# Moving the add, gate and residual of a mixture-of-experts block out of a last stage and into the expert tiles

## The chip, the cores and the metric

The kernel runs on one core of one Trainium2 chip. The metric is device time in microseconds (us) of one execution. The program is compiled for one core, and the other cores of the chip are idle.

## The reference, cut to what matters

The input is x, 2048 tokens of 256 values (8 batches of 256 tokens). All of it is fp32.

```
xn  = layernorm(x)
s   = attention(xn)           # 8 differential heads, causal, 128-wide q and k, 256-wide v, output projection
ffn = sum over the 2 chosen of 8 experts of  w_e * ( silu(xn Wg_e) * (xn Wu_e) ) Wd_e,  plus a bias
out = x + s * silu(ffn)
```

Each token has two experts, so its ffn row is the sum of two rows y, made at two different times. The gate silu needs both.

## The kernel before, in words

Every matmul is done as three fp16 matmuls (high by high, low by high, high by low; `three`, L696 to L700). The attention stage runs over 64 steps (8 batches by 8 heads). Beside it GpSimd sends each normalised token, through an indirect DMA, to its two slots in `xrow_dram`, sorted by expert (`dispatch`, L574). A row of `xrow_dram` is 512 fp16 values and two words: a row number for the result (L558; for empty slots L586) and the routing weight. `store_s` (L425) writes the attention output of a batch to `s_dram`, 256 KB each.

The expert stage runs over NS = 39 tiles of 128 slots. Each engine has its own unrolled loop (`tiles`, L372; a step is one tile), and in step i

- SyncE (SP) issues, in this order: the transposing load of tile i from `xrow_dram` into `xgT` (L474), the load of the two words into `xm` (L477), then for tile i-2 two DMA transposes of the hidden rows, high part (L488) and low part (L491), into `hT`;
- TensorE does gate and up of tile i (18 matmuls into GUP), then down of tile i-2 (17 matmuls into YP), which waits for `hT`;
- ScalarE does silu of tile i (L1103) and the fp16 copy (L1107);
- VectorE does gate times up (L1476), the low part (L1480, L1481), and for tile i-2 the weighing of the rows into `yy` (L1468);
- GpSimd scatters the weighed rows of tile i-2 to `y_dram` through an indirect DMA (L682), each row to its own place: a token's first expert in the first 2048 rows, its second in the next.

After the tiles comes a last stage on whole arrays in another token layout. SP loads x again (FX, L513), waits until all scatters have landed, and loads `y_dram` in 8 pieces of 512 KB (L518). Per piece VectorE adds the two rows (L1496), ScalarE takes silu (L1119), VectorE multiplies by s (L1501), GpSimd adds x (L693; the last piece on VectorE, L1514), and SP stores 256 KB of `out` (L521). The array of s for it (FS, 2 MB) is loaded from `s_dram` ahead of the first tile's work on SP (L509), behind the last expert weight load (L507) and ahead of the first hidden transposes (L488).

The order of the work on each engine is the order in which its block issues; the only ties between engines are the semaphores. SP's plain DMAs and its transposes share one hardware queue (q1 in the profile); GpSimd's DMAs go through the software queue (q0).

Of the kernel before, what the change touches and what calls it, by code (L numbers as in the profile page):

```python
# [8 lines left out]
I32 = mybir.dt.int32  # L9
# [32 lines left out]
ROW = 516  # L42
# [10 lines left out]
def build(nc, x, wqkv, qkb, vb, lam_in, sub, wo, outb, gw, wgu, wd, fbias, out):  # L53
    xrow_dram = nc.dram_tensor("xrow_dram", (SLOTS, ROW // 2), F32, kind="Internal").ap()
    y_dram = nc.dram_tensor("y_dram", (2 * T + NPAD * P, D), F32, kind="Internal").ap()
    xT_dram = nc.dram_tensor("xT_dram", (B * P, 4 * S), F16, kind="Internal").ap()
    s_dram = nc.dram_tensor("s_dram", (T, D), F32, kind="Internal").ap()

    with ExitStack() as ctx:
# [3 lines left out]
        def sem(name):  # L63
            return ctx.enter_context(nc.semaphore(name))
# [12 lines left out]
        FX = gu32[:, 0:4096].rearrange("p (t d) -> p t d", t=NT)  # L77
        FY = gu32[:, 4096:12288].rearrange("p (k t d) -> p k t d", k=2, t=NT)
# [47 lines left out]
        xm = view(8 * 2).rearrange("p (b w) -> p b w", b=8)  # L126
# [4 lines left out]
        FS = view(4096).rearrange("p (t d) -> p t d", t=NT)  # L131
# [201 lines left out]
        s_fin_x_in = sem("s_fin_x_in")  # L333
        s_fin_s_in = sem("s_fin_s_in")
        s_fin_y_in = [sem(f"s_fin_y_in{i}") for i in range(NT // 2)]
# [4 lines left out]
        s_fin_out = sem("s_fin_out")  # L340
# [31 lines left out]
        def tiles(eng, step, experts=None):  # L372

            if experts:
                experts(0, 6, 0)
            for j in range(6):
                step(0, j)
            with eng.Fori(0, N8) as u:
                if experts:
                    experts(u + NQ, 10, 4)  # L380
                for j in range(8):
                    step(u, j + 6)
            if experts:
                experts(NQ - 1, 6, 4)
            for j in range(NS - 6 - 8 * N8 + 2):
                step(N8, j + 6)
# [6 lines left out]
        def nth(u, j, lag, of):  # L393

            return u * (8 // of) + ((j - lag) // of + 1)
# [3 lines left out]
        def _(eng):  # L399
# [65 lines left out]
            def load(u, j):  # L465

                i, live = tile_of(u, j, 0)
                if not live:
                    return
                if pos(i - 3):  # L470
                    eng.wait_ge(s_gup, i - 3)
                rows = ds(i * P, P)
                eng.sem_inc(s_transpose_turn, 1)
                eng.dma_start_transpose(xgT[:, j % 4, :, :], xrow_dram[rows, 0:256].bitcast(F16)).then_inc(s_xgT_in[j % 4], 16)  # L474
                if pos(i - 7):
                    eng.wait_ge(s_y_out[j % 4], 16 * nth(u, j, 8, 4))
                eng.dma_start(xm[:, j % 8, :], xrow_dram[rows, 256:258]).then_inc(s_xm_in[j % 8], 16)  # L477
# [34 lines left out]
            eng.wait_ge(s_gup, NS)  # L512
            eng.dma_start(FX, x.rearrange("(p t) d -> p t d", p=P)).then_inc(s_fin_x_in, 16)  # L513
            for j in range(4):
                eng.wait_ge(s_y_out[j], 16 * ((NS + 3 - j) // 4))
            y2 = y_dram[0:2 * T, :].rearrange("(k p t) d -> p k t d", k=2, p=P)
            for b in range(NT // 2):
                eng.dma_start(FY[:, :, 2 * b:2 * b + 2, :], y2[:, :, 2 * b:2 * b + 2, :]).then_inc(s_fin_y_in[b], 16)  # L518
            for b in range(NT // 2):
                eng.wait_ge(s_fin_done, b + 1)  # L520
                eng.dma_start(out.rearrange("(p t) d -> p t d", p=P)[:, 2 * b:2 * b + 2, :], FX[:, 2 * b:2 * b + 2, :]).then_inc(s_fin_out, 16)  # L521
            eng.wait_ge(s_fin_out, 16 * (NT // 2))
# [3 lines left out]
        def _(eng):  # L526
# [31 lines left out]
            eng.iota(XROW[:, :, :, 256].bitcast(I32), pattern=[[P, NT], [T, 2]], base=0, channel_multiplier=1).then_inc(s_fields, 1)  # L558
# [22 lines left out]
            def pad_rows():  # L581

                eng.wait_ge(s_wqlo, NG - 1)
                eng.memset(PADR, 0.0).then_inc(s_pad_zero, 1)
                eng.wait_ge(s_pad_zero, 1)
                eng.iota(PADR[:, :, 256].bitcast(I32), pattern=[[P, NPAD]], base=2 * T, channel_multiplier=1).then_inc(s_pad_rows, 1)  # L586

            def dispatch_pads(k):

                eng.wait_ge(s_pad_slots, 1)  # L590
                eng.wait_ge(s_pad_rows, 1)
                eng.indirect_dma_start(xrow_dram, bass.IndirectOffsetOnAxis(ap=sp[:, k:k + 1].bitcast(U32), axis=0),
                                       PADR[:, k, :], None).then_inc(s_scat_out, 16)
# [78 lines left out]
            eng.wait_ge(s_fields, 3)  # L672
# [3 lines left out]
            def scatter(u, j):  # L676
# [5 lines left out]
                eng.indirect_dma_start(y_dram, bass.IndirectOffsetOnAxis(ap=xm[:, (j - 2) % 8, 0:1].bitcast(U32), axis=0),  # L682
                                       yy[:, (j - 2) % 4, :], None).then_inc(s_y_out[(j - 2) % 4], 16)

            tiles(eng, scatter)
            for j in range(4):
                eng.wait_ge(s_y_out[j], 16 * ((NS + 3 - j) // 4))

            eng.wait_ge(s_fin_x_in, 16)
            for b in range(NT // 2 - 1):  # L690
                t = slice(2 * b, 2 * b + 2)
                eng.wait_ge(s_fin_mul, b + 1)
                eng.tensor_tensor(FX[:, t, :], FX[:, t, :], FY[:, 1, t, :], ALU.add).then_inc(s_fin_done, 1)  # L693
# [234 lines left out]
        def _(eng):  # L928
# [169 lines left out]

            def tile(u, j):
                i, live = tile_of(u, j, 0)  # L1100
                if live:
                    eng.wait_ge(s_gup, i + 1)
                    act(sg[:, j % 2, :], GUP[:, j % 2, 0:FF], ACT.Silu, scale=1.0 / ES).then_inc(s_silu, 1)  # L1103
                    eng.wait_ge(s_hmul, i + 1)
                    if pos(i - 1):
                        eng.wait_ge(s_hT_in[j % 2], 32 * nth(u, j, 2, 2))
                    act(hr[:, j % 2, 0:FF], sg[:, j % 2, :], ACT.Copy).then_inc(s_hhi, 1)  # L1107
                if isinstance(i, int) and i == 0:
# [8 lines left out]
            for b in range(NT // 2):  # L1117
                eng.wait_ge(s_fin_add, b + 1)
                act(FY[:, 1, 2 * b:2 * b + 2, :], FY[:, 0, 2 * b:2 * b + 2, :], ACT.Silu).then_inc(s_fin_silu, 1)  # L1119
# [3 lines left out]
        def _(eng):  # L1123
# [346 lines left out]

            def tile(u, j):
                i, live = tile_of(u, j, 0)
                par = j % 2
                if live:
                    eng.wait_ge(s_silu, i + 1)
                    v.scalar_tensor_tensor(out=sg[:, par, :], in0=GUP[:, par, FF:GUW], scalar=HS / ES, in1=sg[:, par, :],  # L1476
                                           op0=ALU.mult, op1=ALU.mult).then_inc(s_hmul, 1)
                    eng.wait_ge(s_hhi, i + 1)
# [9 lines left out]
                weigh_rows(u, j)  # L1488

            tiles(eng, tile)  # L1490


            def before_gate(b):
                t = slice(2 * b, 2 * b + 2)
                eng.wait_ge(s_fin_y_in[b], 16)
                v.tensor_tensor(FY[:, 0, t, :], FY[:, 0, t, :], FY[:, 1, t, :], ALU.add).then_inc(s_fin_add, 1)  # L1496

            def after_gate(b):
                t = slice(2 * b, 2 * b + 2)
                eng.wait_ge(s_fin_silu, b + 1)  # L1500
                v.tensor_tensor(FY[:, 1, t, :], FS[:, t, :], FY[:, 1, t, :], ALU.mult).then_inc(s_fin_mul, 1)  # L1501

            eng.wait_ge(s_fin_s_in, 16)
            for b in range(NT // 2):
                before_gate(b)
                if b >= 1:
                    after_gate(b - 1)
            after_gate(NT // 2 - 1)

            t = slice(NT - 2, NT)  # L1510
            eng.wait_ge(s_fin_x_in, 16)
            eng.wait_ge(s_fin_mul, NT // 2)
            eng.wait_ge(s_fin_done, NT // 2 - 1)
            v.tensor_tensor(FX[:, t, :], FX[:, t, :], FY[:, 1, t, :], ALU.add).then_inc(s_fin_done, 1)  # L1514
# [38 lines left out]
```

## Time and profile before

| | |
|---|---|
| runs | 832.44, 834.79, 834.71 us; median 834.71 |
| the profiled execution, its time | 831.89 us |
| its span | 830.1 us |
| TensorE busy | 697.0 us (84%) |
| VectorE busy | 582.1 us (70%) |
| ScalarE busy | 466.2 us (56%) |
| GpSimd busy | 364.6 us (44%) |
| mean DMA throughput over the span | 89 GB/s |

"Busy" leaves out registers, branches, semaphores and the issue of DMAs on SP; an indirect DMA on GpSimd counts as busy while it is issued. "To landing" is the time from the start of a DMA's issue until its semaphore is complete. PEclk is the granted TensorE clock as a share of 2.4 GHz. Times in the trace count from the start of the span. The 1.8 us between span and time lie around it.

### The profile page before, as it was taken

How to read it: one execution, taken by the hardware profiler on the slowest of the kernel's cores; microseconds unless marked ns; L12 is line 12 of the kernel's file. 1: busy time of each engine (PE TensorE's matmuls, PEld its weight loads, DVE VectorE, ACT ScalarE, POOL GpSimd, SP SyncE). 2: the span in 40 equal slices, each digit the busy share in tenths (PEclk: the TensorE clock that was granted, in tenths of full speed). 3: DMA queues.
4: the chain of work that ended last, by engine and by line, in shares of the span. 5: the costliest groups of instructions: out<-in, count | busy, mean ns of one | idle time of the engine just before them, and what ended most of it. 6: DMA issues, size and time to landing. Idle time of an engine off the chain costs nothing.

```text
span 830.1 us, 19267 instructions
## 1 busy us (share of the span) xinstructions
PE 697.0 (84%) x5909; PEld 551.2 (66%) x5910; DVE 582.1 (70%) x1382; ACT 466.2 (56%) x1376; POOL 364.6 (44%) x420
## 2 busy tenths in 40 slices
PE   0645798999999999999999999847699999999920
PEld 0534687888888888888888888733466666666610
DVE  5897767888888888888888889857344343444326
ACT  2824667777877778777787777745222222222201
POOL 3674867544445444454444547881011111111114
PEclk9777999999999999999999999988799999999965
DMA  9501231011101101101110111154665555555584
GB/s 317 228 9 60 78 125 66 18 46 35 47 13 47 35 13 47 36 14 45 47 35 13 47 36 50 48 198 164 155 117 114 121 118 111 112 116 114 108 257 185
DMA packets 104070, 73.52 MB, mean 89 GB/s; under 512 B 87200, under 2 KB 91552, under 8 KB 103776
## 3 DMA queue, kind: packets, MB, share of 16 engines
q1 hardware_dynamic: 99280, 61.70, 27.3%
q0 software_dynamic: 3744, 10.27, 3.6%
q10 hardware_dynamic: 1008, 1.07, 0.5%
q8 instruction: 21, 0.34, 0.2%
q14 instruction: 17, 0.14, 0.1%
HBM read 37.55 MB, written 16.29 MB: 65 GB/s over the span
## 4 chain that ended last, share of the span: by engine, by line
PE 33%; issue 25%; POOL 18%; DVE 12%; ACT 7%; DMA 4%; POOLq 1%; SPq 1%; ACTq 0%; DVEq 0%
PE PS L698 10%; PE PS L699 10%; PE PS L700 10%; POOL GU L619 4%; POOL stage L620 4%; POOL WK L601 3%; POOL GU L622 2%; ACT WK L1019 2%; POOL rm L642 2%; POOL xrow_dram L578 2%; PE PS L825 2%; DMA WK<-WK 2%; DVE rc L1408 1%; DMA GU<-in_x 1%; ACT WK L1068 1%
## 5 line engine op out<-in xcount | busy, mean ns | idle before, releaser
L698 PE MATMUL PS<-W,WK 128*128 128x256 f16 (+1 forms) x579 | 160.0, 276 | 17.4 <-DMA WK<-WK 15.8
L699 PE MATMUL PS<-W,WK 128*128 128x256 f16 (+1 forms) x579 | 160.1, 276 | 0.0
L700 PE MATMUL PS<-W,WK 128*128 128x256 f16 (+1 forms) x579 | 159.9, 276 | 0.0
L698 PE MATMUL PS<-WK 128*128 128x256 f16 (+1 forms) x448 | 116.4, 260 | 15.7 <-ACT WK L1019 13.2
L642 POOL TENSOR_TENSOR rm<-ms,half_c 128x2 f32<-128x2 f32 x64 | 45.4, 710 | 190.4 <-DVE ms L1395 190.3
L682 POOL DMA_INDIRECT y_dram<-WK x39 | 37.5, 961 | 199.2 <-DVE WK L1468 198.9
L1019 ACT ACTIVATE WK<-PS,ngm 128x128 f32<-128x128 f32 (+1 forms) x256 | 105.3, 442 | 19.9 <-DVE ngm L1340 19.9
L699 PE MATMUL PS<-WK 128*128 128x256 f16 (+1 forms) x448 | 116.5, 260 | 0.0
L700 PE MATMUL PS<-WK 128*128 128x256 f16 (+1 forms) x448 | 116.4, 260 | 0.0
L698 PE MATMUL PS<-WK,W 128*128 128x256 f16 x384 | 107.1, 279 | 2.9 <-issue 2.7
L699 PE MATMUL PS<-WK,W 128*128 128x256 f16 x384 | 107.3, 279 | 0.0
L700 PE MATMUL PS<-WK,W 128*128 128x256 f16 x384 | 107.2, 279 | 0.0
L1476 DVE SCALAR_TENSOR_TENSOR WK<-PS,WK 128x704 f32<-128x704 f32 x39 | 34.7, 891 | 84.8 <-ACT WK L1103 84.8
L1068 ACT ACTIVATE WK<-PS,rc 128x256 f32<-128x256 f32 x128 | 53.6, 470 | 71.1 <-DVE rc L1408 71.1
L1103 ACT ACTIVATE WK<-PS 128x704 f32<-128x704 f32 x39 | 29.5, 756 | 108.4 <-PE PS L700 94.3
L698 PE MATMUL PS<-GU,WK 128*128 x234 | 85.8, 367 | 0.9 <-DVE WK L1476 0.9
L1226 DVE SCALAR_TENSOR_TENSOR WK<-PS,qkb,WK 128x256 f16<-128x256 f32 x192 | 83.3, 475 | 3.3 <-ACT WK L1005 2.4
L699 PE MATMUL PS<-GU,WK 128*128 x234 | 85.5, 365 | 0.0
L700 PE MATMUL PS<-GU,WK 128*128 x234 | 85.3, 365 | 0.0
L1005 ACT ACTIVATE WK<-PS,qkb 128x256 f16<-128x256 f32 x192 | 81.7, 491 | 6.0 <-PE PS L700 5.8
L698 PEld LDWEIGHTS PS<-W,WK 128*128 128x128 f16 x579 | 57.4, 99 | 28.0 <-issue 17.3
L825 PE MATMUL PS<-ident,WK 128*128 128x128 f32 x256 | 42.6, 290 | 36.3 <-ACT WK L1068 35.9
(191 smaller groups left out, 1776.7 us busy)
## 6 DMA issues: line engine op xcount, KB each, us to landing
stage<-in_wgu SPq DMA_DIRECT2D x16, 704.0 KB, 4.0
GU<-in_wqkv SPq DMA_DIRECT2D x4, 1024.0 KB, 14.0
GU<-y_dram SPq DMA_DIRECT2D x8, 512.0 KB, 7.4
stage<-in_wd SPq DMA_DIRECT2D x4, 768.0 KB, 4.4
W<-in_wd SPq DMA_DIRECT2D x4, 768.0 KB, 6.6
GU<-in_x SPq DMA_DIRECT2D x4, 512.0 KB, 8.7
s_dram<-WK SPq DMA_DIRECT2D x8, 256.0 KB, 2.2
WK<-s_dram SPq DMA_DIRECT2D x1, 2048.0 KB, 9.9
```

The source lines that it names most:

```text
L619: eng.tensor_tensor(hi, w, sc, ALU.mult).then_inc(s_gu_mul, 1)
L642: eng.tensor_tensor(rm[:, par, :], ms[:, par, :], half_c[:, 0:2], ALU.pow).then_inc(s_rms, 1)
L682: eng.indirect_dma_start(y_dram, bass.IndirectOffsetOnAxis(ap=xm[:, (j - 2) % 8, 0:1].bitcast(U32), axis=0), yy[:, (j - 2) % 4, :], None). ...
L698: nc.tensor.matmul(o, ah, bh, start=first, stop=False, **kw)
L699: nc.tensor.matmul(o, al_, bh, start=False, stop=False, **kw)
L700: return nc.tensor.matmul(o, ah, bl, start=False, stop=last, **kw)
L825: l = nc.tensor.transpose(bOT[:, (q * 2 + eb) * P:(q * 2 + eb + 1) * P], on[:, par, q, eb * P:eb * P + P], ident32[:, :])
L1005: l = act(dst, bPJ[i][:, m * S:m * S + S], ACT.Identity, bias=qkb64[:, col:col + 1])
L1019: l = act(ee[:, par, m, c], bS[:, m, c], ACT.Exp, bias=ngm[:, par, q, m:m + 1], scale=SCALE, accum_out=rs[:, par, m, q:q + 1])
L1068: l = act(on[:, par, q, :], bPV[:, q * VD:q * VD + VD], ACT.Copy, scale=rc[:, par, q:q + 1])
L1226: last = v.scalar_tensor_tensor(out=dst, in0=bPJ[i][:, m * S:m * S + S], scalar=qkb64[:, col:col + 1], in1=hi_, op0=ALU.add, op1=ALU.subtract)
L1476: v.scalar_tensor_tensor(out=sg[:, par, :], in0=GUP[:, par, FF:GUW], scalar=HS / ES, in1=sg[:, par, :], op0=ALU.mult, op1=ALU.mult).then_i ...
```

## The change

`y_dram` and `s_dram` are replaced by one table `yxs_dram` with a row of 3 KB per token: its y (1 KB), its x (1 KB) and its s (1 KB). In steps:

- SP copies all of x from DRAM into both the y and the x field, 2 MB each, after the xT stores and ahead of the first expert weight load. `store_s` writes into the s field.
- A row of `xrow_dram` has one word more: the token's row in the output, the weight, and the number of its y field seen as rows of 1 KB. GpSimd does one more `iota` at each of two places.
- GpSimd in step i of the expert stage: scatters y of tile i-2 into the y field; scatters finished rows of tile i-3 to `out`, after the previous such scatter has landed; waits until the y scatter of tile i-2 has landed, and gathers the rows of tile i-1 (128 rows of 3 KB) from the table into one of two buffers. All three have a bounds check, which drops the empty slots.
- VectorE in step i: after gate times up it adds, for tile i-3, its own y to the gathered y (`add_other`, waits for the gather); after the weighing of tile i-2 it multiplies silu by s and adds x for tile i-3 (`finish`).
- ScalarE in step i: after the fp16 copy it takes silu of the sum of tile i-3 (`gate`).
- A token's row of `out` is written twice, first with only one expert's y, and again by the later of its two tiles, whose gather is after the landing of the earlier tile's y.
- The loads of FS, FX and `y_dram`, and the last stage are gone. The tiles loop is one step longer.

```diff
+    yxs_dram = nc.dram_tensor("yxs_dram", (T, 3 * D), F32, kind="Internal").ap()
+    y_rows = yxs_dram.rearrange("t (f d) -> (t f) d", f=3)
-            for j in range(NS - 6 - 8 * N8 + 2):
+            for j in range(NS - 6 - 8 * N8 + 3):
...
-                eng.dma_start(s_dram[ds(b * S, S), :].rearrange("(q p) d -> p q d", p=P),
+                eng.dma_start(yxs_dram[ds(b * S, S), 2 * D:3 * D].rearrange("(q p) d -> p q d", p=P),
                               so.rearrange("p (q d) -> p q d", q=2)).then_inc(s_s_out, 16)
+            for f in range(2):
+                eng.dma_start(yxs_dram[:, f * D:f * D + D], x).then_inc(s_x_copied, 16)
...
                 if pos(i - 7):
-                    eng.wait_ge(s_y_out[j % 4], 16 * nth(u, j, 8, 4))
-                eng.dma_start(xm[:, j % 8, :], xrow_dram[rows, 256:258]).then_inc(s_xm_in[j % 8], 16)
+                    eng.wait_ge(s_fin_out[j % 2], 16 * nth(u, j, 8, 2))
+                eng.dma_start(xm[:, j % 8, :], xrow_dram[rows, 256:259]).then_inc(s_xm_in[j % 8], 16)
...
-            eng.wait_ge(s_s_out, 16 * B + 16)
-            eng.dma_start(FS, s_dram.rearrange("(p t) d -> p t d", p=P)).then_inc(s_fin_s_in, 16)
             tiles(eng, tile)
...
+            def scatter_y(u, j):
+                i, live = tile_of(u, j, 2)
...
+                eng.wait_ge(s_yev, i - 1)
+                eng.indirect_dma_start(y_rows, token(j, 2, 2), yy[:, (j - 2) % 4, :], None,
+                                       bounds_check=3 * T - 1, oob_is_err=False).then_inc(s_y_out[(j - 2) % 4], 16)
+            def scatter_out(u, j):
+                i, live = tile_of(u, j, 3)
...
+                eng.wait_ge(s_fin_done, i - 2)
+                if pos(i - 3):
+                    eng.wait_ge(s_fin_out[1 - par], 16 * nth(u, j, 4, 2))
+                eng.indirect_dma_start(out, token(j, 3), fg[:, par, :], None,
+                                       bounds_check=T - 1, oob_is_err=False).then_inc(s_fin_out[par], 16)
+            def gather_rows(u, j):
+                i, live = tile_of(u, j, 1)
...
+                eng.wait_ge(s_xm_in[(j - 1) % 8], 16 * nth(u, j, 1, 8))
+                if pos(i - 1):
+                    eng.wait_ge(s_y_out[(j - 2) % 4], 16 * nth(u, j, 2, 4))
+                if pos(i - 2):
+                    eng.wait_ge(s_fin_done, i - 2)
+                par = (j - 1) % 2
+                eng.indirect_dma_start(yxs[:, par, :, :].rearrange("p f n -> p (f n)"), None, yxs_dram, token(j, 1),
+                                       bounds_check=T - 1, oob_is_err=False).then_inc(s_rows_in[par], 16)
+            def tile(u, j):
...
+                scatter_y(u, j)
+                scatter_out(u, j)
+                gather_rows(u, j)
...
+            def gate(u, j):
+                eng.wait_ge(s_fin_add, i - 2)
+                if pos(i - 4):
+                    eng.wait_ge(s_fin_out[par], 16 * nth(u, j, 5, 2))
+                act(fg[:, par, :], yxs[:, par, 0, :], ACT.Silu).then_inc(s_fin_silu, 1)
...
+            def add_other(u, j):
+                eng.wait_ge(s_yev, i - 2)
+                eng.wait_ge(s_rows_in[par], 16 * nth(u, j, 3, 2))
+                v.tensor_tensor(y, y, yy[:, (j - 3) % 4, :], ALU.add).then_inc(s_fin_add, 1)
+            def finish(u, j):
+                eng.wait_ge(s_fin_silu, i - 2)
+                v.tensor_tensor(fg[:, par, :], fg[:, par, :], yxs[:, par, 2, :], ALU.mult).then_inc(s_fin_mul, 1)
+                eng.wait_ge(s_fin_mul, i - 2)
+                v.tensor_tensor(fg[:, par, :], fg[:, par, :], yxs[:, par, 1, :], ALU.add).then_inc(s_fin_done, 1)
```

## Rows read from the trace of the kernel before

**Rows 1.** Windows: stretch, length, busy (count) per engine, PEclk, DMA share, GB/s.

```profile
576.00:582.00 6.00, 0.35 (x3) 0.00 (x0) 4.73 (x6) 3.72 (x4) 0.00 (x0) 0.81 0.84 304
582.00:588.00 6.00, 0.03 (x1) 0.03 (x2) 3.08 (x3) 1.00 (x3) 0.00 (x0) 0.50 1.08 277
600.00:780.00 180.00, 180.00 (x1163) 113.51 (x1161) 74.29 (x133) 51.04 (x66) 31.71 (x34) 1.00 0.57 116
797.00:830.00 33.00, 0.08 (x1) 0.00 (x0) 16.91 (x18) 5.04 (x8) 12.09 (x8) 0.50 0.60 222
```

**Rows 2.** Chain of waits, end of the span: start, length, what.

```profile
797.12 0.49 DVE WK L1468
...
798.39 2.60 DMA y_dram<-WK
...
802.45 6.12 DMA GU<-y_dram
...
823.59 0.69 DVE GU L1514
```

**Rows 3.** Chain of waits, start of the expert stage.

```profile
576.18 0.33 SPq L453
...
577.52 1.30 SPq L488
578.93 8.81 DMA WK<-WK
```

**Rows 4.** Timeline of VectorE in the steady stretch: start, length, instruction, idle before.

```profile
702.78 0.48 DVE L1468 SCALAR_TENSOR_TENSOR WK<-PS,WK,fb_s 128x256 f32<-128x256 f32 x1
705.48 0.89 DVE L1476 SCALAR_TENSOR_TENSOR WK<-PS,WK 128x704 f32<-128x704 f32 x1 [2.22 <-ACT WK L1103]
710.90 0.89 DVE L1476 SCALAR_TENSOR_TENSOR WK<-PS,WK 128x704 f32<-128x704 f32 x1 [2.32 <-ACT WK L1103]
712.73 0.23 DVE L1480 TENSOR_TENSOR WK<-WK 128x64 f16<-128x64 f32 x1 [0.94 <-ACT WK L1107]
```

**Rows 5.** Timeline of GpSimd, same stretch and near the end.

```profile
704.05 0.96 POOL L682 DMA_INDIRECT y_dram<-WK  x1 [4.56 <-DVE WK L1468]
791.95 0.96 POOL L682 DMA_INDIRECT y_dram<-WK  x1 [0.30 <-issue]
```

**Rows 6.** DMA by queue and issue in 600 to 780 us: count, median us to landing.

```profile
q1 hardware_dynamic: 71952, 16.43, 49.5%
q0 software_dynamic: 1584, 4.33, 7.3%
WK<-WK SPq DMA_TRANSPOSE x68, 2.7
y_dram<-WK POOLq DMA_INDIRECT x34, 2.7
```

**Rows 7.** DMA issues of the whole page: count, KB each, median us to landing.

```profile
stage<-in_wgu SPq DMA_DIRECT2D x16, 704.0 KB, 4.0
GU<-y_dram SPq DMA_DIRECT2D x8, 512.0 KB, 7.4
out<-GU SPq DMA_DIRECT2D x8, 256.0 KB, 2.0
WK<-xT_dram SPq DMA_DIRECT2D x7, 256.0 KB, 2.6
```

**Rows 8.** Single lines: duration ns min/median/max, first and last start.

```profile
L578 POOL DMA_INDIRECT xrow_dram<-GU,sli x32: 956/960/1219, 70.0 to 136.6; - x32
L586 POOL IOTA GU<- x1: 149/149/149, 87.0 to 87.0; 128x7 int32 x1
L1496 DVE TENSOR_TENSOR GU<-GU x8: 677/680/1172, 805.2 to 819.4; 128x512 f32<-128x512 f32 x8
L1119 ACT ACTIVATE GU<-GU x8: 629/630/631, 806.0 to 820.1; 128x512 f32<-128x512 f32 x8
```

**Rows 9.** Timeline of SP in the steady stretch.

```profile
708.61 1.23 SPq L491 DMA_TRANSPOSE WK<-WK  x1
```

More of the change, by code:

```diff
@@ L41 @@
 WGC = 4096 // NG
-ROW = 516
+ROW = 518
 LAMBDA_INIT = 0.8 - 0.6 * math.exp(-0.3)
@@ L332, in build @@
         s_transpose_turn = sem("s_transpose_turn")
-        s_fin_x_in = sem("s_fin_x_in")
-        s_fin_s_in = sem("s_fin_s_in")
-        s_fin_y_in = [sem(f"s_fin_y_in{i}") for i in range(NT // 2)]
+        s_x_copied = sem("s_x_copied")
+        s_rows_in = [sem(f"s_rows_in{i}") for i in range(2)]
         s_fin_add = sem("s_fin_add")
@@ L339, in build @@
         s_fin_done = sem("s_fin_done")
-        s_fin_out = sem("s_fin_out")
+        s_fin_out = [sem(f"s_fin_out{i}") for i in range(2)]
         def pos(value):
@@ L507, in _ @@
             load_wd(7)
-            eng.wait_ge(s_s_out, 16 * B + 16)
-            eng.dma_start(FS, s_dram.rearrange("(p t) d -> p t d", p=P)).then_inc(s_fin_s_in, 16)
             tiles(eng, tile)
[L512 to L522, printed above, removed]
+            for h in range(2):
+                eng.wait_ge(s_fin_out[h], 16 * ((NS + 1 - h) // 2))
         @block.gpsimd
@@ L671, in _, with token @@
             eng.wait_ge(s_slots_ready, 1)
-            eng.wait_ge(s_fields, 3)
+            eng.wait_ge(s_fields, 4)
             steps(eng, step)
-            def scatter(u, j):
+            def token(j, lag, f=0):
+                return bass.IndirectOffsetOnAxis(ap=xm[:, (j - lag) % 8, f:f + 1].bitcast(U32), axis=0)
+            def scatter_y(u, j):
                 i, live = tile_of(u, j, 2)
@@ L681, in scatter @@
                 eng.sem_inc(s_scatter_turn, 1)
[L682 to L693, printed above, removed]
+                eng.indirect_dma_start(y_rows, token(j, 2, 2), yy[:, (j - 2) % 4, :], None,
+                                       bounds_check=3 * T - 1, oob_is_err=False).then_inc(s_y_out[(j - 2) % 4], 16)
@@ new lines, in scatter_out @@
+            def scatter_out(u, j):
+                i, live = tile_of(u, j, 3)
+                if not live:
+                    return
+                par = (j - 3) % 2
+                eng.wait_ge(s_fin_done, i - 2)
+                eng.sem_inc(s_scatter_turn, 1)
+                if pos(i - 3):
+                    eng.wait_ge(s_fin_out[1 - par], 16 * nth(u, j, 4, 2))
+                    eng.sem_inc(s_scatter_turn, 1)
+                eng.indirect_dma_start(out, token(j, 3), fg[:, par, :], None,
+                                       bounds_check=T - 1, oob_is_err=False).then_inc(s_fin_out[par], 16)
@@ new lines, in gather_rows @@
+            def gather_rows(u, j):
+                i, live = tile_of(u, j, 1)
+                if not live:
+                    return
+                eng.wait_ge(s_xm_in[(j - 1) % 8], 16 * nth(u, j, 1, 8))
+                if pos(i - 1):
+                    eng.wait_ge(s_y_out[(j - 2) % 4], 16 * nth(u, j, 2, 4))
+                eng.sem_inc(s_scatter_turn, 1)
+                if pos(i - 2):
+                    eng.wait_ge(s_fin_done, i - 2)
+                    eng.sem_inc(s_scatter_turn, 1)
+                par = (j - 1) % 2
+                eng.indirect_dma_start(yxs[:, par, :, :].rearrange("p f n -> p (f n)"), None, yxs_dram, token(j, 1),
+                                       bounds_check=T - 1, oob_is_err=False).then_inc(s_rows_in[par], 16)
@@ L696, in three @@
+            def tile(u, j):
+                if isinstance(u, int) and u * 8 + j == 0:
+                    eng.wait_ge(s_x_copied, 32)
+                    eng.wait_ge(s_s_out, 16 * B + 16)
+                scatter_y(u, j)
+                scatter_out(u, j)
+                gather_rows(u, j)
+            tiles(eng, tile)
+            for h in range(2):
+                eng.wait_ge(s_fin_out[h], 16 * ((NS + 1 - h) // 2))
         def three(o, ah, al_, bh, bl, first, last, **kw):
@@ L1097, in _ @@
             wd_hi(3)
+            def gate(u, j):
+                i, live = tile_of(u, j, 3)
+                if not live:
+                    return
+                par = (j - 3) % 2
+                eng.wait_ge(s_fin_add, i - 2)
+                if pos(i - 4):
+                    eng.wait_ge(s_fin_out[par], 16 * nth(u, j, 5, 2))
+                act(fg[:, par, :], yxs[:, par, 0, :], ACT.Silu).then_inc(s_fin_silu, 1)
             def tile(u, j):
@@ L1107, in tile @@
                     act(hr[:, j % 2, 0:FF], sg[:, j % 2, :], ACT.Copy).then_inc(s_hhi, 1)
+                gate(u, j)
                 if isinstance(i, int) and i == 0:
@@ L1469, in weigh_rows @@
                                        op0=ALU.mult, op1=ALU.add).then_inc(s_yev, 1)
+            def add_other(u, j):
+                i, live = tile_of(u, j, 3)
+                if not live:
+                    return
+                par = (j - 3) % 2
+                eng.wait_ge(s_yev, i - 2)
+                eng.wait_ge(s_rows_in[par], 16 * nth(u, j, 3, 2))
+                y = yxs[:, par, 0, :]
+                v.tensor_tensor(y, y, yy[:, (j - 3) % 4, :], ALU.add).then_inc(s_fin_add, 1)
+            def finish(u, j):
+                i, live = tile_of(u, j, 3)
+                if not live:
+                    return
+                par = (j - 3) % 2
+                eng.wait_ge(s_fin_silu, i - 2)
+                v.tensor_tensor(fg[:, par, :], fg[:, par, :], yxs[:, par, 2, :], ALU.mult).then_inc(s_fin_mul, 1)
+                eng.wait_ge(s_fin_mul, i - 2)
+                v.tensor_tensor(fg[:, par, :], fg[:, par, :], yxs[:, par, 1, :], ALU.add).then_inc(s_fin_done, 1)
             def tile(u, j):
@@ L1477, in tile @@
                                            op0=ALU.mult, op1=ALU.mult).then_inc(s_hmul, 1)
+                add_other(u, j)
+                if live:
                     eng.wait_ge(s_hhi, i + 1)
@@ L1488, in tile @@
                 weigh_rows(u, j)
+                finish(u, j)
             tiles(eng, tile)
[L1493 to L1514, printed above, removed]
 def kernel(**inputs):
```

20 lines of the change are left out of this document (8 added, 12 removed).

## The prediction, as it was made before the changed kernel ran

> **What bounds the kernel now.** I read the table of windows first [rows 1]. From 600 to 780 us, 33 of the 39 tiles, TensorE is busy for all of the 180.00 us at the full granted clock. From 576 to 588 us it does almost nothing, and from 797 us to the end nothing at all: 33 us at the end in which VectorE works 16.9 and GpSimd 12.1. So there are three places: a stall at the start of the expert stage, a steady stretch that TensorE bounds, and a last stage that it has no part in. The chain of waits says what each stall is made of. At the end [rows 2] it goes from the weighing of the last rows (797.12) over the landing of their scatter (2.60) to the loads of `y_dram` (6.12) and then through VectorE and GpSimd to the last add, which ends at 824.28; its store lands in about 2.0 [rows 7], at 826.3. At the start [rows 3] SP issues the last weight load at 576.18 and the hidden transposes at 577.52 and 578.93; the second takes 8.81 us to land, against 2.7 in the steady stretch [rows 6], and TensorE waits for it. Between the two issues lies the FS load of 2 MB, in the same queue ahead of the transposes; the DMA engines are full there (share 0.84 and 1.08, 304 and 277 GB/s [rows 1]).
>
> One step of the steady stretch takes 5.42 us (two L1476, 705.48 and 710.90 [rows 4]). VectorE idles over 2 us of it, GpSimd over 4 [rows 5], and the DMA engines are at 0.57 [rows 1].
>
> **The start of the stage: -5.8 us.** FS is gone. Ahead of the transposes remains the weight load of 768 KB, issued at 576.18. At 277 GB/s [rows 1] its data take 2.8 us, with about 1.8 of fixed time (worked out below) it is through at 580.8, and the second transpose, then issued at about 578.2, lands about 1 us after it, at 581.9, instead of 587.7. It can't land before 578.2 + 2.7 = 580.9, so the gain is at most 6.8; if the weight load alone holds it as long as now, it is 0. What is late next: tile 1's transposes wait for the same queue and come earlier as well; tile 2's hidden rows come from ScalarE and VectorE, which end their weight splits at about 584 in either kernel, but TensorE has down 0, gate and up 3 and down 1 to do at reduced clock before it asks for them. I take 5.8.
>
> **The end: -18.8 us.** In place of the last stage there is a chain over the last tiles, at the times of the trace of before. The scatter of tile 37 starts at 791.95 now, 0.96 + 0.30 after that of tile 36 [rows 5]. In the changed kernel tile 36's scatter starts at 790.7 and lands 2.7 later [rows 6], at 793.4; the gather of 37 is issued from 793.8 to 794.8, the y scatter of 37 starts at 795.1 and lands at 797.8, and the gather of 38 starts at 798.2. TensorE's part is as before: the last weighing ends at 797.6. With 4.0 us for that gather (transposes are over by then) its rows are in at 802.2. Add, silu, multiply, add: an add of 512 columns is 0.68 and a silu of 512 is 0.63 [rows 8], so about 0.37 each for three VectorE operations on 256 (0.34 in proportion, at most the 0.48 of L1468 [rows 4]) and 0.42 for silu, with gaps 1.8, to 804.0. The scatter to `out` starts 0.8 after VectorE is done (703.26 to 704.05 [rows 4, 5]) and lands 2.7 later: 807.5, against 826.3. The row scatter of tile 37, which it waits for, is issued from about 800.9 and landed at 803.6, before that. A gather of 3.0 makes it -19.8, one of 7.4 -15.4.
>
> **The front: +0.3 us.** The two copies of x (4 MB moved) are issued once the xT stores are out, at some 32 us, and the next DMA on SP is the weight load at 60; nothing on the path waits on SP between. At 277 GB/s they take 15 us, inside that gap; if the gap were not there, they would cost those 15. The added iotas are 0.15 [rows 8] on GpSimd, one of them in the first attention batch between the indirect DMAs, where GpSimd also makes the rms that VectorE waits for; two of them is 0.3, its cover gone. The third word of `xm` and rows of 1036 in place of 1032 bytes cost nothing that can be told: the same number of descriptors in the shadow of transposes. `store_s` writes rows of 1 KB as before.
>
> **The steady stretch: +3.7 us.** Work first. GpSimd issues three indirect DMAs in place of one: 0.96 each, with 0.30 between them [rows 5], 3.8 of 5.42 us. The bounds check, the gather direction and rows of 3 KB are in no row; from below such an issue costs 0.96, and the widest of the 32 dispatches with VectorE busy beside them took 1.22 [rows 8]; I take 0.96, the median of either. VectorE gets 3 x 0.37 = 1.1 us, and ScalarE 0.42; `add_other` fits into the 0.94 that VectorE waits for the fp16 copy, and `finish` into the 2.2 before the next L1476 [rows 4]. None of that is on the path.
>
> Then the waits. GpSimd's gather of tile i-1 waits for the landing of y of tile i-2; behind it in order are only the next tile's scatters. With the weighing done at 703.26 [rows 4], y starts at 704.05 and lands at 706.75 [rows 5, 6]; in between the `out` scatter is issued; the gather starts at about 707.15. It is asked for by `add_other` two steps later, which must start by 712.73 - 0.37 = 712.36 [rows 4] so as not to delay L1480. So the gather has 5.2 us, or the growth dy of the y landing and the gather's own time G together have 5.2. If they have more, VectorE stalls, the low part, the weighing, and with it the next scatter but one are late by as much: a loop over two steps, (G + dy - 5.2)/2 for each of 37 tiles.
>
> G and dy. The 33 scatters of the stretch took 7.3% of the 16 engines for 180 us [rows 6]: 0.40 us each for 128 KB. The gather, three times as much, is 1.2, `out` 0.40: 1.6 of 5.42 more, and the share goes from 0.57 to 0.86. Of the 2.7 of a y scatter, 0.40/0.43 = 0.9 are data if it gets only what the others leave, so 1.8 are fixed, and G = 1.8 + 1.2/0.43 = 4.6. Ends: 256 KB in 2.6 and 704 KB in 4.0 [rows 7] give 3.0 for 384 KB on free engines; the 512 KB loads of `y_dram`, eight in a queue, took 7.4. I take 4.5. dy: the gather of the tile before is started at 701.7, lands at 706.2, and is ahead of y in the same queue; y's 0.9 of data then lands it at 707.1 or a little after, so dy is 0 to 1; I take 0.9, and get (4.5 + 0.9 - 5.2)/2 x 37 = 3.7 us. With that GpSimd's own turn, 2.7 + 0.9 + 0.4 + 0.96 + 0.3 = 5.3, is still under 5.42.
>
> The transposes share the engines. The low part's is issued at 708.61 [rows 9] and lands at 711.4; gate and up of that tile ended at about 704.6 (the silu before L1476 at 705.48 takes 0.8), and its down comes after two further steps, at 715.4. They have 4 us to spare; on SP the three issues and the small load make 4.1 of 5.42.
>
> **Sum.** 831.9 (the profiled execution's own time, span 830.1 and 1.8 around it) - 5.8 - 18.8 + 0.3 + 3.7 = 811.3 us. The median of the three runs is 2.8 above that execution, so 814 in the measure of the runs. Less than 0.3% (2.5 us) is what a measurement of this kernel can't tell from no change.
>
> **The rivals.** (A) The loop over two steps never shows: G + dy stays under 5.2, as on free engines (3.0). For it: the queues are served in turn, and y under load takes no longer than 2.7. Then 831.9 - 5.8 - 19.8 + 0.3 = 806.6, 809 as runs. The Trainium skill, "DMA: Bandwidth & Descriptors", section "Anatomy of one DMA — SWDGE (gpsimd) path", has a DMA issued from GpSimd take 2.0 us plus its bytes at 436 GB/s; an estimate by it is 2.9 for the gather and 2.3 for y, and the sum would be A's. The trace has 2.7 for y.
>
> (B) The start doesn't gain: the weight load ahead holds the transposes, or TensorE comes up at half clock (0.50 in 582 to 588 [rows 1]) and is late later. 817 as own time, 820 as runs.
>
> (C) The loop becomes the bound, slower than before. Place: `add_other` waits for the gather. It decides from G + dy = 5.2 + 2 x 24.3/37 = 6.5 on, where the loss eats the gain. At the 7.4 of the `y_dram` loads it costs 2.2/2 x 37 = 41: 831.9 - 5.8 - 15.4 + 0.3 + 41 = 852, 855 as runs. For it: a share of 0.86 leaves little room for bursts. Against: the 7.4 stood behind other loads of its queue. The same page of the Trainium skill, section "Latency and other measured facts", gives 0.2 us on average and 2 us at high load for an access to HBM; an estimate by it adds up to 1.8 to each of the two landings, which would be C. No row shows it: y at a share of 0.57 lands in 2.7.
>
> (D) The issues with a bounds check are long. At 2.0 each GpSimd needs 3 x 2.3 = 6.9 a tile, 1.5 over, 37 times: +55 in place of 3.7, 866 as runs. From 1.5 each (5.4 a tile) it begins. Nothing in the profile speaks for it but that no row excludes it.
>
> **How the numbers follow.** Forecast (805 to 824) 0.46, A 0.13, B 0.13, C 0.20, D 0.08. Of C 0.03 ends faster, 0.02 within 0.3% and 0.15 slower, of D 0.01, 0.01 and 0.06. Faster: 0.46 + 0.13 + 0.13 + 0.04 = 0.76; same 0.03; slower 0.21. The range goes from 803 (A with the start's full gain) to 838, the light end of C; what lies above it is C's and D's 0.18. The likeliest one's own range is 805 to 824.
>
> **What would show it.** In the profile of the changed kernel: the hidden transposes' landing at the start near 3 to 4 us and TensorE's gap there some 6 instead of 11.6; L1476 in steps of 5.42 to 5.55; gathers at 4 to 5 and y at 3 to 3.6 to landing; VectorE waiting for gathers by tenths of a us; the indirect DMAs at 0.96; the DMA share near 0.86; some 10 us from the last weighing to the last landing. I am wrong if a step of the steady stretch is over 6.1 us (C or D; which, the issue's length says), or if TensorE waits there for `hT`, which would make the transposes and not the gathers the price of the traffic.

## The result, and the profile after

The changed kernel takes 847.7 us (median of 4 runs, 844.9 to 850.2), the kernel before 833.6 (4 runs, 832.4 to 834.8): ratio 1.017, 95% interval 1.014 to 1.020. It is 14 us slower, 1.7%, where 20 faster were forecast. Its profiled execution has a span of 845.4 us against 830.1.

First, where the 15.3 us of span went. Two ends of the expert stage are marked by TensorE's first down after its stall at the start, and by the last weighing on VectorE. In the timelines of TensorE, VectorE and GpSimd of the changed kernel (start, length, instruction, idle before) they and the last scatter are

```profile
583.35 0.39 PE L724 MATMUL PS<-W,WK 128*128 x1 [6.16 <-DMA WK<-WK]
...
831.67 0.48 DVE L1502 SCALAR_TENSOR_TENSOR WK<-PS,WK,fb_s 128x256 f32<-128x256 f32 x1
...
841.74 0.98 POOL L690 DMA_INDIRECT out<-WK  x1 [2.02 <-DMA out<-WK]
```

Before, the first down started at 587.98 (the landing of [rows 3] plus 0.2) and the last weighing ended at 797.6 [rows 2]. So up to the first down the kernel gained 4.6 us, from the last weighing to the end of the span it went from 32.5 to 13.3, a gain of 19.2, and between the two it went from 209.6 to 248.8, a loss of 39.2. Over 37 steps that is 1.06 us each. The stretch that answers to the third of [rows 1] shows it, in the table of windows (columns as there): TensorE is busy 157 of 180 us in place of all 180.

```profile
600.00:780.00 180.00, 157.23 (x981) 94.00 (x980) 89.30 (x193) 50.99 (x82) 85.28 (x82) 0.99 0.79 161
```

What it waits for, in the list of waits from 620 to 800 us (who, for what, us in total, times, longest):

```profile
DVE WK L1514 <- DMA WK<-yxs_dram,WK: 88.4, 27, 5.1
...
POOL WK L706 <- DVE WK L1502: 48.7, 18, 3.6
...
PE PS L724 <- DMA WK<-xrow_dram: 17.6, 18, 1.6
...
PE PS L724 <- DMA WK<-WK: 6.9, 3, 2.8
```

VectorE stands some 3.3 us in every step before its add, for the gather; that is the largest wait, and the one that the prediction had looked at. But GpSimd waits too, before the gather (L706). The list puts that down to L1502, which the gather has no semaphore from; what it does wait for is the landing of the y scatter. Its timeline, answering to [rows 5]:

```profile
706.45 1.04 POOL L706 DMA_INDIRECT WK<-yxs_dram,WK  x1 [2.40 <-DVE WK L1502]
707.79 1.01 POOL L676 DMA_INDIRECT yxs_dram<-WK  x1 [0.30 <-issue]
709.11 0.99 POOL L690 DMA_INDIRECT out<-WK  x1 [0.31 <-issue]
712.87 1.26 POOL L706 DMA_INDIRECT WK<-yxs_dram,WK  x1 [2.77 <-DVE WK L1502]
714.43 1.01 POOL L676 DMA_INDIRECT yxs_dram<-WK  x1 [0.30 <-issue]
```

The y scatter is issued at once when the gather is (0.30 of issue between them), so its rows are ready and wait for GpSimd, not GpSimd for them. (The gather also has a wait for VectorE's `finish`, L1525, but the `out` scatter ahead of it has already waited for the same count.) The DMA issues from 620 to 780 us (count, median us to landing), beside [rows 6]:

```profile
WK<-yxs_dram,WK POOLq DMA_INDIRECT x25, 4.4
WK<-xrow_dram SPq DMA_TRANSPOSE x25, 4.2
yxs_dram<-WK POOLq DMA_INDIRECT x24, 4.1
...
out<-WK POOLq DMA_INDIRECT x24, 3.7
```

y at 707.79 plus 4.1 is 711.9; the gather starts 1.0 later, at 712.87, and the next y scatter 1.56 behind it (1.35 in most steps). That is a turn of 4.1 + 1.0 + 1.35 = 6.45 us. The y scatters of the stretch start 6.5 us apart on average, single ones 4.8 to 8.0, and the step follows the landing: over the 24 y scatters from 620 to 780 us the landing goes from 2.4 to 5.1, and the gather starts 1.0 to 1.1 behind it in 22 of them (1.3 and 2.0 in the others). VectorE in the same steps, beside [rows 4]:

```profile
704.44 0.43 DVE L1514 TENSOR_TENSOR WK<-WK 128x256 f32<-128x256 f32 x1 [3.31 <-DMA WK<-yxs_dram,WK]
...
705.65 0.48 DVE L1502 SCALAR_TENSOR_TENSOR WK<-PS,WK,fb_s 128x256 f32<-128x256 f32 x1
...
710.73 0.43 DVE L1514 TENSOR_TENSOR WK<-WK 128x256 f32<-128x256 f32 x1 [3.01 <-DMA WK<-yxs_dram,WK]
...
711.94 0.48 DVE L1502 SCALAR_TENSOR_TENSOR WK<-PS,WK,fb_s 128x256 f32<-128x256 f32 x1
```

The add at 710.73 takes the gather issued at 706.45; the weighing behind it ends at 712.42, and its rows are scattered only at 714.43, 2.0 later where GpSimd needed 0.8 before [rows 4, 5].

This gave two theories. **T**, GpSimd's turn: landing of y, start and issue of the gather, next y. **L**, the loop over two steps through `add_other`, as the prediction put it. Beside them stands **B**, the throughput of the DMA engines (the letter as in the expectations below; the prediction's own rival B is another, that the start doesn't gain).

### The profile page after: what moved, and what is told of

It reads as the page before. It is cut to its first block and busy times, and to the rows that moved or that the text cites. A ratio compares the mean times of both kernels' runs of the same rounds, so it can differ in the third digit from the quotient of the medians.

```text
span 845.4 us, 19854 instructions
## 1 busy us (share of the span) xinstructions
PE 703.9 (83%) x5909; PEld 549.5 (65%) x5910; DVE 605.9 (72%) x1482; ACT 475.0 (56%) x1407; POOL 437.7 (52%) x493
## 3 DMA queue, kind: packets, MB, share of 16 engines
q10 hardware_dynamic: 1008, 1.07, 0.4%
## 5 line engine op out<-in xcount | busy, mean ns | idle before, releaser
L724 PE MATMUL PS<-W,WK 128*128 128x256 f16 (+1 forms) x579 | 161.7, 279 | 21.4 <-DMA WK<-WK 19.7
L725 PE MATMUL PS<-W,WK 128*128 128x256 f16 (+1 forms) x579 | 161.8, 279 | 0.0
L726 PE MATMUL PS<-W,WK 128*128 128x256 f16 (+1 forms) x579 | 161.7, 279 | 0.0
L1514 DVE TENSOR_TENSOR WK<-WK 128x256 f32<-128x256 f32 x39 | 16.6, 426 | 120.0 <-DMA WK<-yxs_dram,WK 120.0
L706 POOL DMA_INDIRECT WK<-yxs_dram,WK x39 | 43.2, 1107 | 112.8 <-DVE WK L1502 65.6
L1134 ACT ACTIVATE WK<-WK 128x256 f32<-128x256 f32 x39 | 16.2, 416 | 112.8 <-DVE WK L1514 112.8
```

The source lines that it names most:

```text
L706: eng.indirect_dma_start(yxs[:, par, :, :].rearrange("p f n -> p (f n)"), None, yxs_dram, token(j, 1), bounds_check=T - 1, oob_is_err=Fals ...
L724: nc.tensor.matmul(o, ah, bh, start=first, stop=False, **kw)
L725: nc.tensor.matmul(o, al_, bh, start=False, stop=False, **kw)
L726: return nc.tensor.matmul(o, ah, bl, start=False, stop=last, **kw)
L1134: act(fg[:, par, :], yxs[:, par, 0, :], ACT.Silu).then_inc(s_fin_silu, 1)
L1514: v.tensor_tensor(y, y, yy[:, (j - 3) % 4, :], ALU.add).then_inc(s_fin_add, 1)
```

## The experiments

**The add behind the weighing.** In `tile` on VectorE:

```
-                add_other(u, j)
...
                 weigh_rows(u, j)
+                add_other(u, j)
                 finish(u, j)
```

> The changed kernel with add_other moved behind the weighing on VectorE, so that the low part of the hidden rows and the next y no longer stand behind the wait for the gather. Theory T (GpSimd's turn: a gather waits for the landing of the y scatter before it, 4.1 us, plus 1.0 until it starts, and the next y is issued 1.35 after the gather starts; the sum, 6.4 to 6.6, is the step): the step stays 6.4 to 6.6 us and the time 844 to 850. Rival L (the loop over two steps through add_other, the way the prediction put it): VectorE's wait no longer holds the y rows, the step falls to 5.4 to 5.7 us and the time to 815 to 822.

Measured: 851.0 us (848.8 to 853.8), ratio to before 1.022 (1.019 to 1.025). The weighing no longer stands behind the gather, and nothing is gained; the time is 1 us past the range that T gave. From its DMA issues and the timelines of VectorE and GpSimd:

```profile
yxs_dram<-WK POOLq DMA_INDIRECT x24, 4.4
...
707.94 0.47 DVE L1502 SCALAR_TENSOR_TENSOR WK<-PS,WK,fb_s 128x256 f32<-128x256 f32 x1
710.84 0.43 DVE L1514 TENSOR_TENSOR WK<-WK 128x256 f32<-128x256 f32 x1 [2.43 <-DMA WK<-yxs_dram,WK]
...
713.29 1.04 POOL L706 DMA_INDIRECT WK<-yxs_dram,WK  x1 [3.10 <-DVE WK L1525]
714.64 1.01 POOL L676 DMA_INDIRECT yxs_dram<-WK  x1 [0.30 <-issue]
```

The rows weighed at 708.4 are scattered at 714.6: they wait 6 us for GpSimd. With y at 4.4 the turn is 6.75, which is this kernel's step (24 y scatters in 160 us). L falls as the cause.

**No turn.** y goes to a table that nothing reads, and the wait goes:

```
+    y2_dram = nc.dram_tensor("y2_dram", (T, 3 * D), F32, kind="Internal").ap()
+    y_rows = y2_dram.rearrange("t (f d) -> (t f) d", f=3)
...
-                if pos(i - 1):
-                    eng.wait_ge(s_y_out[(j - 2) % 4], 16 * nth(u, j, 2, 4))
```

> The y rows are scattered to a table of their own, which nothing reads, and the gather no longer waits for their landing; all transfers keep their size and number. Leaves out: the sum lacks the other expert's rows. T: the turn on GpSimd is gone, the step falls to 5.4 to 5.6 us and the time to 812 to 820, with landings of 4 us and a DMA share of 0.8 to 0.9. Rival B (throughput: the DMA engines with transposes, y, gather and out are what bounds): the step stays over 6.2 us and the time over 840. L also expects a gain, since the gathers start earlier.

Measured: 804.8 us (803.5 to 805.4), ratio 0.966 (0.964 to 0.967), better than T's own figure. Its window and the step on GpSimd:

```profile
600.00:780.00 180.00, 179.88 (x1161) 113.28 (x1159) 110.88 (x234) 61.25 (x99) 100.39 (x99) 1.00 0.95 197
...
704.76 1.01 POOL L677 DMA_INDIRECT y_dram<-WK  x1 [1.67 <-DVE WK L1523]
706.08 0.98 POOL L691 DMA_INDIRECT out<-WK  x1 [0.31 <-issue]
707.37 1.04 POOL L704 DMA_INDIRECT WK<-yxs_dram,WK  x1 [0.30 <-issue]
710.27 1.01 POOL L677 DMA_INDIRECT y_dram<-WK  x1 [1.85 <-DVE WK L1523]
```

All three transfers are there, TensorE is busy for 179.9 of 180 us and GpSimd waits for VectorE again, at a DMA share of 0.95. So B is out: the engines can carry this traffic, and what cost the time was the wait. The 24.5 us that TensorE waited for transposes (17.6 + 6.9 above) are gone as well, although the share is higher: they were a consequence. The way of it, read from the order of the blocks: SP issues the next tile's load behind the low part's transpose, the low part stood behind VectorE's wait for the gather, and the gather behind the turn.

**A gather of the y field only**, all waits kept:

```
-                eng.indirect_dma_start(yxs[:, par, :, :].rearrange("p f n -> p (f n)"), None, yxs_dram, token(j, 1),
-                                       bounds_check=T - 1, oob_is_err=False).then_inc(s_rows_in[par], 16)
+                eng.indirect_dma_start(yxs[:, par, 0, :], None, y_rows, token(j, 1, 2),
+                                       bounds_check=3 * T - 1, oob_is_err=False).then_inc(s_rows_in[par], 16)
```

> All waits and their order stay; the gather brings only the y field, 128 rows of 1 KB in place of 3 KB. Leaves out: x and s of the finish are whatever the buffer holds. T, with the y landing of 4.1 us put down to the 384 KB that stand ahead of it in the same queue: y lands in 2.7 to 3.1, the turn is 5.1 to 5.5, so the step is 5.42 to 5.5 and the time 813 to 820. If the landing is long because of the transposes and the third transfer (rival M), y stays near 4 and the time over 838.

Measured: 813.1 us (811.7 to 814.0), ratio 0.976 (0.974 to 0.978). y lands in 3.2, the turn is 3.2 + 1.0 + 1.35 = 5.55, and 29 gathers in 160 us make a step of 5.5. So the turn's length is set by y's landing, and that by what the gather carries. The next run asks whether it is the total traffic.

**The same, with the missing 256 KB a tile as a plain DMA of SP:**

```
+                if j >= 4:
+                    if j >= 6:
+                        eng.wait_ge(s_beside[j % 2], 16 * (u * 4 + (j - 6) // 2 + 1))
+                    eng.dma_start(beside_w[:, j % 2, :], yxs_dram[(j % 8) * 2 * P:(j % 8) * 2 * P + P, D:3 * D]).then_inc(s_beside[j % 2], 16)
```

> As the run that gathers only the y field (813 us), but the 256 KB a tile that its gather no longer brings are loaded all the same, by a plain DMA of SP (128 rows of 2 KB) in SP's own queue into a buffer that nobody reads, issued behind the small load of xm. Leaves out what that run left out. Traffic is again that of the changed kernel, but GpSimd's queue has only 128 KB ahead of y. If the place in the queue makes y's landing long: y in 3.2 to 3.6 us, step 5.42 to 5.8, 813 to 825. If the total traffic does: y at 4 or more, step over 6.2, over 838.

Measured: 818.4 us (814.5 to 820.3), ratio 0.981 (0.978 to 0.984). Window, then DMA issues:

```profile
600.00:780.00 180.00, 174.65 (x1118) 107.94 (x1117) 101.69 (x218) 59.29 (x94) 96.44 (x93) 1.00 0.90 191
...
WK<-yxs_dram SPq DMA_DIRECT2D x28, 256.0 KB
...
yxs_dram<-WK POOLq DMA_INDIRECT x28, 3.1
```

With the engines at 0.90, more than the 0.79 of the changed kernel, y lands in 3.1 (single ones in 2.4 to 5.5): it isn't the total load. 256 KB a tile in the gather cost y 1.0 us, the same 256 KB as a plain load of SP nothing that the median of its landing shows, and the whole kernel 5 us. That it is the queue is not shown by this run alone, as the moment changed too. The gather starts 1.3 us ahead of the y scatter; the plain load starts 0.2 to 2.7 us behind it:

```profile
708.07 1.01 POOL L682 DMA_INDIRECT yxs_dram<-WK  x1 [0.30 <-DMA out<-WK]
...
709.51 0.44 SPq L483 DMA_DIRECT2D WK<-yxs_dram  x1
```

No run puts the plain load ahead of y. By the Trainium skill, "DMA: Bandwidth & Descriptors", section "Queues, rings and completion order", each DMA engine takes the descriptors of one ring in their order and goes round between rings; the two runs fit it (4.1 behind the large gather in y's ring, 3.1 beside the large load in another), but do not prove it.

**The gather in two**, x and s ahead of the wait, the y rows behind it:

```
+                eng.indirect_dma_start(yxs[:, par, 1:3, :].rearrange("p f n -> p (f n)"), None, xs_dram, token(j, 1),
+                                       bounds_check=T - 1, oob_is_err=False).then_inc(s_rows_in[par], 16)
+                if pos(i - 1):
+                    eng.wait_ge(s_y_out[(j - 2) % 4], 16 * nth(u, j, 2, 4))
+                eng.sem_inc(s_scatter_turn, 1)
+                eng.indirect_dma_start(yxs[:, par, 0, :], None, y_rows, token(j, 1),
+                                       bounds_check=T - 1, oob_is_err=False).then_inc(s_rows_in[par], 16)
```

> The changed kernel with the gather in two: x and s (2 KB rows, a table of their own) are gathered for tile i-1 behind the out scatter, ahead of the wait for y's landing, and only the y rows (1 KB) are gathered behind that wait, so directly ahead of the next y scatter. The result and the bytes are the same; GpSimd issues four indirect DMAs a tile in place of three. If what stands directly ahead of y in the software queue makes its landing long: y in 3.0 to 3.4, the turn 3.2 + 1.0 + 1.35 = 5.5 to 5.7 (four issues at 1.33 make 5.3, no more), the time 814 to 826. If the bytes of a tile as such do: y at 4, the step over 6.4, the time 845 or more.

Measured: 830.5 us (828.6 to 840.1), ratio 1.0005 (0.997 to 1.004): by the ratios 14 us better than the changed kernel, but outside both ranges that were expected (814 to 826, 845 or more). The y landings aren't in this trace; from the start of a y scatter to the start of the next y gather its timeline has 4.5, 5.4 and 4.2 us:

```profile
707.03 1.03 POOL L676 DMA_INDIRECT y_dram<-WK  x1 [0.30 <-issue]
...
711.54 1.02 POOL L708 DMA_INDIRECT WK<-y_dram,WK  x1 [0.30 <-issue]
712.86 1.03 POOL L676 DMA_INDIRECT y_dram<-WK  x1 [0.30 <-issue]
...
718.27 1.01 POOL L708 DMA_INDIRECT WK<-y_dram,WK  x1 [1.74 <-DMA y_dram<-WK]
719.59 1.03 POOL L676 DMA_INDIRECT y_dram<-WK  x1 [0.30 <-issue]
...
723.81 1.01 POOL L708 DMA_INDIRECT WK<-y_dram,WK  x1 [0.56 <-issue]
```

The three issues ahead of the y gather (y, `out`, x and s) make 4.0 the least; some steps reach it, and in others the y landing is still the last. So it isn't only what stands directly ahead of y; the 2 KB rows in the same queue, issued 2.6 us after one y scatter and 2.9 to 4.4 before the next, still cost more than half: the y scatters start 6.2 us apart, against 5.5 with the gather of 1 KB rows and 6.5 in the changed kernel. How the queue spreads that is open.

**Half the rows**, all waits and their order kept. A token's later slot gets the index for gather and `out`, its earlier slot that for y; the other index is out of bounds:

```
+            r(v.tensor_tensor(late, slf[:, 0, :], slf[:, 1, :], ALU.is_gt))
+            for n, (k, w, m) in enumerate(((1, 256, 2.0 * T), (0, 256, -2.0 * T), (0, 258, 4.0 * T), (1, 258, -4.0 * T))):
+                v.scalar_tensor_tensor(out=XROW[:, :, k, w].bitcast(I32), in0=late, scalar=m, in1=rowf[:, n, :],
+                                       op0=ALU.mult, op1=ALU.add).then_inc(s_fields, 1)
```

> The changed kernel with all its waits and its order, but each row gets its indices by whether it is the earlier or the later of its token's two: earlier rows have an index out of bounds for the gather and the out scatter, later rows one for the y scatter. The three transfers of a tile then move half the rows on average, and the result is the same. T: y's landing falls to about 3.1 to 3.4 on average (early tiles mostly y, late tiles mostly gather), the turn to 5.4 to 5.8, the time to 815 to 828. If the landing doesn't depend on the bytes, the step stays 6.5 and the time near 848. Five small VectorE operations more in the routing: below 1 us.

Measured: 826.3 us (822.1 to 828.4), ratio 0.990 (0.987 to 0.994): the changed kernel's waits and order, and 1% faster than before. Its y landings from 600 to 640 us and from 760 to 790:

```profile
yxs_dram<-WK POOLq DMA_INDIRECT x7, 2.7
...
yxs_dram<-WK POOLq DMA_INDIRECT x5, 4.0
```

The slots are sorted by expert, so towards the end a tile has few earlier rows, y carries little and the gather nearly all. y's landing nevertheless grows from 2.7 to 4.0. It grows with the gather ahead of it, and with the `out` scatter, which grows along with the gather, and not with its own bytes.

**FS early**, in the kernel before:

```
+            eng.wait_ge(s_s_out, 16 * B + 16)
+            eng.dma_start(FS, s_dram.rearrange("(p t) d -> p t d", p=P)).then_inc(s_fin_s_in, 16)
             eng.wait_ge(s_wdlo, 5)
             load_wd(7)
-            eng.wait_ge(s_s_out, 16 * B + 16)
-            eng.dma_start(FS, s_dram.rearrange("(p t) d -> p t d", p=P)).then_inc(s_fin_s_in, 16)
```

> The kernel before, with the 2 MB load of s (FS) issued ahead of SP's wait for the last weight load instead of behind that load, so that it isn't between it and the hidden transposes. If the queue position of FS is what held the first transposes (the prediction's step for the start): the second transpose lands in 3 to 4 us instead of 8.8, TensorE's gap of 11.6 us becomes 6 to 7, and the time falls by 4.5 to 6 us, to 828 to 829. If the gap has another cause (weights' splits, the last weight load): no change, 833 to 834.

Measured: 828.6 us (827.6 to 828.7), ratio 0.994 (0.993 to 0.996). The second transpose at the start, which took 8.81 us to land in [rows 3], and TensorE's first down, which waits for it:

```profile
579.55 1.31 SPq L491 DMA_TRANSPOSE WK<-WK  x1
...
583.74 0.39 PE L698 MATMUL PS<-W,WK 128*128 x1 [4.53 <-DMA WK<-WK]
```

This transpose has no landing in the trace; as TensorE starts 4.2 us behind its issue, it landed in at most that, in place of 8.8. Moving FS alone is worth 4.6 us by the medians and 4.2 by the first down (583.74 for 587.98). The start of the stage is settled by itself.

**A version without the turn.** On top of the half rows. A tile's gathered rows (later slots) are now never those its own y scatter writes (earlier slots), so the gather need not come before that scatter, and can wait for a landing that is a step old:

```
                 scatter_y(u, j)
+                gather_rows(u, j)
+                scatter_out(u, j)
...
-                    eng.wait_ge(s_y_out[(j - 2) % 4], 16 * nth(u, j, 2, 4))
+                    eng.wait_ge(s_y_out[(j - 3) % 4], 16 * nth(u, j, 3, 4))
```

In step i the gather is that of tile i-2 and `out` that of tile i-4. VectorE adds for tile i-3 behind the weighing and finishes tile i-4 in the gap before the low part. Two smaller things go with it: there are four gate buffers in place of two, and an `out` scatter no longer waits for the landing of the one before, as each row of `out` is now written once.

> The half-rows kernel with the turn taken apart: since a tile's gathered rows are no longer those that its own y scatter writes, the gather of tile i-2 is issued behind the y scatter of tile i-2 and waits only for that of tile i-3, a whole step old; out follows at tile i-4, VectorE adds behind the weighing and finishes one step later in the gap before the low part; four gate buffers; the last tile's y scatter is left away as it has no earlier rows. The result is the same. T: step 5.42 us with TensorE busy throughout, last weighing to last landing about 7 us, so 802 to 808. If VectorE or the DMA engines bound at some place beside the turn: a step of 5.6 or more and over 812.

Measured: 806.7 us (806.2 to 807.6, 5 runs), ratio 0.968 (0.966 to 0.970): 26 us better than before, 41 better than the change. Window and, from the waits between 620 and 780 us, GpSimd's and VectorE's:

```profile
600.00:780.00 180.00, 179.97 (x1161) 113.36 (x1160) 112.61 (x232) 63.43 (x99) 100.19 (x98) 1.00 0.74 141
...
POOL yxs_dram L682 <- DVE WK L1509: 52.0, 28, 3.4
...
DVE WK L1521 <- DMA WK<-yxs_dram,WK: 13.4, 19, 2.1
```

TensorE is busy throughout, GpSimd waits for weighed rows as it did before the change, and shows no wait for a landing any more. VectorE still waits 0.7 us for a gather in most steps, in a gap that TensorE doesn't feel.

## Why the prediction was wrong, step by step

- **The end, -18.8 us:** near in size, in part by luck. The spans give a gain of 19.2, but 2.2 of it lies behind the last landing, where the sum has nothing: before, the last store lands at 826.3 and the span ends at 830.1; now the last scatter lands at 843.8 and the span ends at 845.4. From the last weighing to the last landing the gain is 17.0 (28.7 to 11.7, forecast 9.9). Within it the steps miss both ways. The last gather starts at 836.07, 3.5 us behind the landing that it waits for and not 0.4. The same idle time of 3.3 us stands before the last gather in the four runs that keep the turn with a single gather; no run explains it. The last `out` scatter waits for the one ahead of it, and starts 0.8 us later than its rows alone would let it. Against that, the last transfers land in 2.1 to 2.2 where 2.7 and 4.0 were taken, and the reason is that they carry no rows: the last tiles have only empty slots, which the bounds check drops. GpSimd's queue from 830 to 845 us (packets, MB, share), the last gather, and the scatters' landing:

```profile
q0 software_dynamic: 400, 0.00, 1.6%
...
836.07 1.04 POOL L706 DMA_INDIRECT WK<-yxs_dram,WK  x1 [3.33 <-issue]
...
yxs_dram<-WK POOLq DMA_INDIRECT x2, 2.1
```

- **The start and the front, -5.8 and +0.3 us:** -4.6 together, by the first down. The run with FS moved gives 4.2 by the same mark and 4.6 by the medians. The mechanism is the predicted one; the 0.3 can't be told apart.
- **The steady stretch, +3.7 us: this step failed; it is +39.2.** The sentence that failed is that GpSimd's own turn, 2.7 + 0.9 + 0.4 + 0.96 + 0.3 = 5.3, is still under 5.42. The turn was seen and added up, and then used only as a check. Measured it is 4.1 + 1.0 + 1.05 + 0.3 = 6.45. Of the 1.2 too little, 0.5 is y's landing (dy 1.4 in place of 0.9), 0.6 the time from a landing to the start of the gather that waits for it (0.4 was taken, with no row behind it, while [rows 4, 5] had 0.79 for the same thing from VectorE), 0.1 the issue of the gather. With 0.79 in place of 0.4 the sum would have been 5.65, and above the step. The same 0.4 stands in the 5.2 us that the loop over two steps was given. As the turn is over 5.42, it is the step: 1.03 longer by the turn, 1.06 by the spans, for each of 37. The turn also follows the landing at the end of the stage, where y of an empty tile lands in 2.1: from 825.97 to 830.44 GpSimd's step is 4.5.
- **The loop over two steps,** the source of the 3.7, wasn't what bounded. G was right in size (4.5; 4.4 measured). Moving the add out of the loop gained nothing, and taking the turn away brought everything back, with the add in its place.
- **DMA share:** 0.86 was worked out for a step of 5.42; the run that has all transfers at that step shows 0.95, so a tile adds 2.1 us of all engines, not 1.6. With the wait gone it costs nothing that TensorE shows, which is busy all the time: this was the worry of rival C. That TensorE would wait for `hT` was another sign of being wrong; it waited 6.9 us for it and 17.6 for the loads of `xgT`, as a consequence of the turn.
- **Rivals:** the side of C came, but from another place. C's price per us hung on `add_other`; its rule for when to turn slower (G + dy over 6.5; measured 5.8) would have said faster. D is out: in the changed kernel the issues with a bounds check take 0.99 (`out`), 1.01 (y) and 1.07 (gather) at the median, the longest 1.27. The prediction's A and B did not come. Of what the prediction said would show it wrong, a step over 6.1 us did.
- **The estimates by the Trainium skill,** "DMA: Bandwidth & Descriptors", "Anatomy of one DMA — SWDGE (gpsimd) path" (2.9 for the gather, 2.3 for y), are far from the steady stretch (4.4 and 4.1), where the landing includes what is ahead in the queue. Of the two parts that they are made of, a fixed 2.0 us and the bytes, the first is near what the trace has for the transfers without rows at the end, 2.1 to 2.2.

The 1.0 us from y's landing to the start of the gather was seen in the traces (0.95 to 1.1 in most steps of the five kernels with the turn and one gather, up to 2.1 in a few) and not taken apart by a run.

## What to carry to other kernels

Where an in-order engine waits for the landing of its own DMA before it issues the next, write that turn down as a bound of its own, landing plus wake-up plus issue, against the step; it is not covered by work of others, however idle the engine looks. Take its landing with everything that stands in the same queue, and put no term into it without a row. The cure here was to wait for a landing that is a step old. The data allowed it only after a look at which rows really depend on each other: only a token's later row needs the other, and that also halves the rows that move.

## What the runs showed of the hardware that was not expected

- What stood ahead counted more than the load of the DMA engines: y landed in 4.1 us at a share of 0.79 with a 384 KB gather ahead in GpSimd's queue, in 3.1 at 0.90 with 256 KB of it moved to SP's queue and issued behind y. Queue and moment are not separated.
- The engines carried the stage at a share of 0.95 (transposes, gathers, scatters) with TensorE busy for 179.9 of 180 us.
- A scatter with few rows in bounds landed no sooner when a large gather was ahead of it: 4.0 us in the last tiles of the kernel with half the rows, 4.1 for the full scatter of the changed kernel.
- An indirect DMA whose rows are all out of bounds still took 2.1 to 2.2 us to land, on quiet engines.
